# Spreads and scalings of two attention positions moved ahead of a batch of variances

## The edit

TensorE issues the spreads of positions 0 and 1 in slot NORM+8, after the second batch of variance matmuls and ahead of the last score sums of the next chunk, instead of in slot SOFT. VectorE scales positions 0 and 1 first in slot SOFT, then takes the second batch of variances, scales position 2, and takes the last variance; in each slot from SUM on it scales one position further ahead (n+3 instead of n+2). A scaling waits for the projection of its own position instead of that of all nine.

```diff
                             if n in (4, 8):
                                 var_y(i, n - 1)
+                            if n == WINS - 1:
+                                rs_spread(i, 0)
+                                rs_spread(i, 1)
                             if n == 5:
                                 turn_var(i, 0)
                         if front:
                             reduce_scores(m, GROUPS[n])
                     if s == SOFT:
                         if main:
-                            rs_spread(i, 0)
-                            rs_spread(i, 1)
                             turn_var(i, 1)
                             rs_spread(i, 2)
                             var_y(i, WINS - 1)
@@ window_std
                 ve.wait_ge(S["rs_spread"], i * WINS + n + 1)
-                ve.wait_ge(S["proj_mm"], (i + 1) * WINS)
+                ve.wait_ge(S["proj_mm"], i * WINS + n + 1)
@@ round_dve
                     if s == SOFT:
                         if main:
+                            window_std(i, 0)
+                            window_std(i, 1)
                             vary_part(i, 1)
-                            window_std(i, 0)
+                            window_std(i, 2)
                             vary_part(i, 2)
-                            window_std(i, 1)
                         if front:
                             soft_shift(m)
                     if SUM <= s < SUM + WINS:
                         n = s - SUM
-                        if main and n + 2 < WINS:
-                            window_std(i, n + 2)
+                        if main and n + 3 < WINS:
+                            window_std(i, n + 3)
```

## The computation

```python
xs = _layernorm(patches, ln1_g, ln1_b)             # 9 positions per window
q, k, v = split(xs @ w_qkv.T)
attn = softmax(einsum('bhpd,bhqd->bhpq', q, k) * hd ** -0.5)
o = einsum('bhpq,bhqd->bhpd', attn, v) @ w_proj.T + b_proj
o = _layernorm(o, ln2_g, ln2_b)                    # per window and position
for idx, (i, j) in enumerate(positions):           # 3 x 3
    out[:, :, i:i + Ho, j:j + Wo] += o[:, :, idx]
# then: mixture of 8 experts (top 2), a convolution over channels iterated 20 times,
# and a recurrence over the 64 x 64 positions (4096 steps of a sigmoid)
```

## The kernel as it stood

| | |
|---|---|
| median of 3 runs | 8712.11 us |
| profiled execution: time, span | 8718.41 us, 8716.7 us |
| TensorE (PE) busy | 7386.4 us, 85% |
| VectorE (DVE) busy | 5256.0 us, 60% |
| GpSimd (POOL) busy | 3662.0 us, 42% |
| ScalarE (ACT) busy | 2296.6 us, 26% |
| mean granted clock of TensorE, share of full speed | 0.907 |

### One profiled run, no edit

How to read it: one execution, slowest core, us unless ns; L and a number is a source line. 1 busy time by engine, 2 the same in 40 slices (tenths; PEclk the granted TensorE clock), 3 DMA queues, 4 the chain that set the end, 5 groups by cost and what they waited for, 6 DMA issues and landing times.

```text
span 8716.7 us, 167645 instructions
## 1 busy us (share of the span) xinstructions
PE 7386.4 (85%) x60172; PEld 3650.1 (42%) x60877; DVE 5256.0 (60%) x8044; ACT 2296.6 (26%) x6466; POOL 3662.0 (42%) x2669
## 2 busy tenths in 40 slices
PE   6888888888888888888888888888879999999998
PEld 2434444344443444434444444443434444444444
DVE  6888887878888788888788887888740000000000
ACT  1222222222222222222222222222223333333333
POOL 4555555555565555555565555555510000000000
PEclk8888888888888898988888898888889999999999
DMA  0000000000000000000000000000000000000000
GB/s 13 12 11 11 16 11 11 11 11 17 11 11 11 11 16 11 11 11 13 15 11 11 11 14 13 11 11 11 13 16 22 26 22 22 22 24 22 22 22 22
DMA packets 149312, 128.84 MB, mean 15 GB/s; under 512 B 16024, under 2 KB 116512, under 8 KB 149280
## 3 DMA queue, kind: packets, MB, share of 16 engines
q1 hardware_dynamic: 149280, 128.43, 4.8%
HBM read 78.07 MB, written 50.33 MB: 15 GB/s over the span
## 4 chain that ended last, share of the span: by engine, by line
PE 39%; issue 30%; DVE 23%; ACT 4%; DMA 2%; POOL 2%; DVEq 1%; SPq 0%; POOLq 0%; ACTq 0%
PE ps L547 7%; PE ps L755 5%; DVE prod_d L1070 5%; PE ps L634 4%; PE ps L792 4%; PE ps L824 3%; PE ps L711 2%; DMA out<-hs 2%; PE ps L605 1%; DVE win L1294 1%; DVE win L1283 1%; PE ps L754 1%; PE ps L558 1%; POOL hs L361 1%; PE ps L695 1%
## 5 line engine op out<-in xcount | busy, mean ns | idle before, releaser
L494 POOL TENSOR_TENSOR prod_p<-q,k_pad 128x512 f32<-128x512 f32 x768 | 1218.2, 1614 | 525.1 <-PE ps L634 515.5
L291 DVE TENSOR_SCALAR ps<-hs,tiny 128x256 f32<-128x256 f32 x128 | 93.7, 733 | 2118.3 <-ACT hs L345 2114.6
L333 PE MATMUL ps<-spread,ident_b 128*128 128x512 bf16 x3415 | 1328.2, 390 | 0.2 <-issue 0.2
L325 PE MATMUL ps<-hs,v_rec 128*32 128x8 f32 x32768 | 1017.9, 186 | 211.6 <-ACT hs L345 208.9
L345 ACT ACTIVATE hs<-ps 128x8 f32<-128x8 f32 x4096 | 725.9, 177 | 1521.6 <-PE ps L325 1521.6
L325 PEld LDWEIGHTS ps<-hs,v_rec 128*32 128x32 f32 x32768 | 644.8, 108 | 1115.5 <-ACT hs L345 1115.0
L361 POOL TENSOR_TENSOR hs<-hs 128x256 f32<-128x256 f32 x128 | 109.2, 853 | 2137.8 <-ACT hs L345 2137.8
L1283 DVE TENSOR_TENSOR ev<-ps,v_pad 128x512 f32<-128x512 f32 x1280 | 838.5, 685 | 219.2 <-PE ps L711 219.2
L711 PE MATMUL ps<-eT,spread 120*128 120x512 bf16 x1600 | 607.6, 433 | 375.9 <-DVE win L1283 362.0
L482 POOL TENSOR_TENSOR rs<-var,minus_half 128x4 f32<-128x4 f32 (+1 forms) x256 | 322.6, 1260 | 1362.4 <-DVE var L1041 1323.6
L792 PE MATMUL ps<-win,wproj 128*128 128x512 f32 x1152 | 697.8, 691 | 211.4 <-DVE win L1294 208.8
(11 more groups left out here) (209 smaller groups left out, 11956.7 us busy)
## 6 DMA issues: line engine op xcount, KB each, us to landing
xh<-x_halo SPq DMA_DIRECT2D x64, 384.0 KB, 3.2
xres<-x_halo SPq DMA_DIRECT2D x64, 256.0 KB, 3.4
xb_scratch<-xb SPq DMA_DIRECT2D x64, 256.0 KB, 3.5
wx_scratch<-wx SPq DMA_DIRECT2D x64, 256.0 KB, 2.0
hs<-wx_scratch SPq DMA_DIRECT2D x32, 512.0 KB, 3.9
hs<-xb_scratch SPq DMA_DIRECT2D x32, 512.0 KB, 4.2
out<-hs SPq DMA_DIRECT2D x32, 512.0 KB, 4.9
ok<-valid SPq DMA_DIRECT2D x64, 20.0 KB, 1.7
```

Of the source, the lines that this page charges most:

```text
L325: m = pe.matmul(psZ[32 * g:32 * g + 32, h, IMGS * j:IMGS * (j + 1)], v_rec[:, 32 * g:32 * g + 32], prev, start=False, stop=True, skip_grou ...
L333: pe.matmul(ps[:, 7, :], ident_b[:], spread[:, 0:4, :], start=True, stop=True, skip_group_check=True)
L494: pl.tensor_tensor(rows(prod_p[:, n % POOL_RING, :]), rows(q[:]), head_shift(k_pad, SEQ[BY_POOL[n]]), ALU.mult).then_inc(S["prod_pool"], 1)
```

## On the chip

Run time went up by 0.57%.

The kernel takes 8757.39 us after the change (median of 5 runs, 8749.48 to 8785.69) against 8712.76 us before (8711.70 to 8716.86): 1.0057 times as long, 95% interval 1.0040 to 1.0074. By the medians the kernel is slower by some 45 us, about 0.7 us for each of the 64 rounds. The profiled execution after took 8785.69 us and is the longest of the five, so its total is not the typical one.

A forecast was written before the change was run, and what follows sets the result against it. At the seam before the softmax TensorE was taken to run without a gap, with VectorE waiting. Per round 0.2 us lost and 0.3 won nearly cancel, 20 us either way over 64 rounds: 8710 us, range 8682 to 8738.

The forecast's parts named there:

- late copy: Scores' copy on ScalarE, 1.04 us later, ends at 3045.65; turn of the scores and maximum start some 0.2 us later.
- With scalings one position ahead that wait, some 0.3 us, goes: Spread at 3055.56, behind the turn of the exponentials, starts when a scaling has ended; that wait, some 0.3 us, goes.
- TensorE is busy from there to the end of the round: From the spread behind the turn of the exponentials on, TensorE is busy until the round ends; no size given.
- so it reaches the turn of the scores (3045.51) no sooner: At the seam before the softmax, TensorE does the same work in another order, with nothing removed; no size given.
- the spreads, moved ahead, will not stall: Spreads of positions 0 and 1 (1.04 us), moved ahead, run while TensorE is still in its projection and variances.
- the early scalings themselves gain nothing: Two scalings done early by VectorE fill idle time; the maximum waits for the turn of the scores, not for them.
- this chain hands a delay on: VectorE and ScalarE chain from the maximum to the turn of the exponentials (3054.65) keeps its scalings, comes 0.2 us later.
- the way to the other side: Late copy delays the softmax by 0.3 us, normalisation keeps the later wait; 8738 us. Slower by over 0.2%: chance 0.24.

## Afterwards

### Why the prediction was wrong

**The outcome and its cause.** The change made the kernel slower, 8757.39 us against 8712.76 (1.0057 times, interval 1.0040 to 1.0074), because it lengthened two stretches of every round: by 0.51 us where the last scaling now stands ahead of a norm that TensorE needs, and by 0.34 us where the early spreads split narrow matmuls. Scaling position 8 in its old slot again and issuing the two spreads behind the score sums, with everything else of the change kept, gave 8713.92 us, 0.9999 times before (0.9990 to 1.0009).

**The time forecast, 8710 us within 8682 to 8738, rested on a gain and a loss that nearly cancel:** 0.3 us per round won at a wait, 0.2 us lost through a late copy. (0.1 us won in each of 64 rounds would be about 8706 us.) Measured, the stretches that the change touches lost 0.85 us: the gain of 0.3 us was not there, a loss of 0.51 us was not seen, and the loss that was named came out at 0.34. That its size was near is luck, because the copy to which it was put down costs 0.06 us.

**The gain that was not there: "With scalings one position ahead that wait, some 0.3 us, goes".** There was no such wait. The prediction took it that the spread starting at 3055.56, directly behind the turn of the exponentials (their transposition on TensorE), waits for the scaling that ended at 3055.47. That spread is the one of position 7; by the kernel's waits it needs the scaling of position 4, which had ended at 3053.61 (3052.93 + 0.68), and not that of position 5, which ended at 3055.47. TensorE came to the spread when it was through with the turn: the spread starts 0.91 us behind the start of that turn, before the change (3054.65 to 3055.56) and after it (2973.29 to 2974.20). That two things end at about the same time does not make one wait for the other; the spread's row had no idle time in brackets.

**The largest miss: "TensorE is busy from there to the end of the round", so that nothing more could be lost there.** Moving every scaling one slot forward also moves the last one. The scaling of position 8 went ahead of the norm `xn` of the chunk before, in the same slot in which TensorE issues its spread. VectorE takes its instructions in order, so it waited 0.76 us for that spread with the norm behind it. The norm came 0.85 us later (6.22 us behind the start of the third part of the exponentials against 5.37), the matmul on it 0.46 us later (6.95 us against 6.49, with a wait of TensorE of 0.29 us that was not there before), and the stretch from that third part to the end of the round took 11.44 us against 10.93. With that one scaling put back and nothing else, it took 10.93 us again. The prediction did not check what VectorE has between two of the scalings.

**Wrong: "so it reaches the turn of the scores (3045.51) no sooner" was taken to mean as soon.** The prediction argued that TensorE does the same work in another order, and that the spreads, moved ahead, will not stall. They did wait for no engine, but TensorE reached the turn later. The spreads use all 128 columns of weights and were put between the variances and the score sums, which use 32 columns at a time. At a change of kind no weight load ran ahead of its matmul, and the loads paused up to 0.84 us. From the variances to the turn of the second batch it took 3.96 us after the change (2958.35 to 2962.31), and 3.62 us with the same matmuls and the spreads behind the sums (2945.64 to 2949.26). The Trainium skill, in "TensorEngine Tiling (Array Packing)", section Key Properties, says that changing the tiling mode, not just the tile, drains TensorE. The trace is in line with that, with 0.34 us for two more changes; that a drain is all of the 0.34 us is not shown, only that the order of the matmuls is its cause.

**Only a side cost: the late copy of the scores on ScalarE.** The prediction gave it 0.2 us. It did come 1.2 us later, but with the copy moved ahead of the centring the stretch from the variances to the maximum went only from 6.72 to 6.66 us: TensorE itself was late.

**Right: the early scalings themselves gain nothing.** They fill idle time of VectorE (one wait of 5.25 us for the second batch before; after, 2.62 us ahead of the two scalings and 1.63 behind them), and the chain to the maximum runs through TensorE. From the maximum to the third part of the exponentials it is 7.09 us before and after: this chain hands a delay on, as the prediction said. With both costs removed, 8713.92 us is no better than before.

**Named, but too short: the way to the other side.** The prediction named a late copy with nothing won back, and gave 8738 us from 0.4 us per round, although the delay in its condition is 0.3. The stretches that the change touches lost 0.85, and by another way.

**Open: the rest of the round.** 64 rounds of 0.85 us are 54 us, and the median rose by 45. The rest of the round is untouched by the change, but its length goes in steps from round to round: in the profiled execution after the change it added 0.25 us per round, and 11 of 61 rounds took over 102 us, against 1 before. So medians of single edits do not add up: putting back the scaling gave 17 us, moving the spreads 3 us, and both 43. The shortest round of each profiled execution, which holds the least of these steps, does add up: 97.06 us before, 97.88 after, 97.37 with the scaling put back, 97.55 with the spreads moved and 97.08 with both. Against after the change that is 0.51, 0.33 and 0.80 us less. What makes the rest fall one way or the other was not tried.

### What to carry to other kernels

When work is moved one slot forward on an in-order engine, look at the last item of the series: it may now stand ahead of something that another engine is waiting for, and its own input may not be there yet. Keep matmuls with narrow groups of weight columns together: two full-width spreads (eight matmuls) in between cost 0.3 us here, although no wait for another engine was added. Filling idle time of an engine was worth nothing by itself here: first find the rows that wait for that engine, and read from the kernel which instruction each of them waits for.

### What the runs showed of the hardware that was not expected

The length of a round in one run comes in steps, in the kernel before too. Windows of single rounds (busy us of each engine with the number of instructions, then the granted clock, the share and rate of DMA), first three of after, then two of before:

```profile
2885.60:2983.60 98.00, 81.60 (x379) 39.87 (x377) 81.16 (x124) 24.50 (x37) 56.40 (x39) 0.90 0.04 12
2983.60:3084.10 100.50, 85.06 (x378) 41.16 (x376) 79.95 (x124) 24.50 (x37) 54.56 (x39) 0.86 0.04 12
3084.10:3187.00 102.90, 83.42 (x378) 39.91 (x376) 84.41 (x123) 24.48 (x37) 51.82 (x39) 0.87 0.04 12
```

```profile
3163.70:3260.80 97.10, 80.99 (x378) 39.82 (x376) 80.89 (x123) 24.50 (x37) 56.40 (x39) 0.89 0.04 12
2964.20:3064.50 100.30, 84.81 (x379) 41.43 (x377) 80.09 (x124) 24.50 (x37) 54.26 (x39) 0.86 0.04 12
```

The program does the same work in each of them. The granted clock is a mean of stretches at full speed and at half of it: of the kernel before, the 5 us from 2905 us on stand at 1.00 and those from 2920 on at 0.50. In these five windows the rounds at a mean granted clock of 0.86 to 0.87 take 2.5 to 4.9 us longer than those at 0.89 to 0.90, more than everything that the change does to a round. All rounds of over 102 us, in all six profiled executions, stand at 0.87 or less. But the mean clock alone does not set the length: the round before the change from 3064.5 to 3163.7 took 99.2 us at 0.90, 2.1 us more than the next one at 0.89, and the 100.5 us at 0.86 above are less than the 102.9 at 0.87. The runs after the change also spread more (36 us against 5), so that a cost of this size is better read from the stages of the trace than from totals.
